# Mixture-of-experts stage in one core's kernel: slots listed for all experts by rounds of eight, in place of an index product for each later item

## The chip, the cores and the metric

The kernel runs on one core of one Trainium2 chip. The metric is the device time of one execution in microseconds, as the median of several runs. A profiled execution gives a page and a trace; the times in them are counted from the start of the span.

## The reference

A block of three residual steps over 512 tokens of width 512 (`x` is 8 x 64 x 512): an attention readout from a long masked context, causal attention in 16 heads, and a mixture of experts. The change touches only the last.

```python
logits = h @ router_w.T                     # 512 tokens, 64 experts
probs = softmax(logits)
top_vals, top_idx = top_k(probs, 8)         # 8 experts for each token
comb[token, top_idx] = top_vals / sum(top_vals)
for each expert e:                          # I = 128 hidden, H = 512
    g, u = split(h @ gate_up_proj[e].T)
    acc += ((silu(g) * u) @ down_proj[e].T) * comb[:, e]
out = x + acc + sigmoid(h @ shared_expert_gate_w.T) * shared(h)
```

With 512 tokens and 8 choices of 64, an expert has 64 tokens on average. Only chosen pairs have a weight that is not zero, so the kernel computes these alone.

## The kernel before

**Items.** An expert's tokens go into `SL` = 112 slots. The loop runs over `PIPED` = 65 items: the 64 experts, and one spare at place `SPARE` = 54 for an expert with more than 112 tokens (`over_e`); a branch ahead of the loop does the case of still more. `item(q, m)` = 16 q + m; `expert(n)` maps items to experts.

**What has to be known of a slot.** Each slot needs two numbers: the token, and the row of the scratch tensor `rows` where its result goes (512 times the rank of this expert among the token's eight, plus the token). `posp` holds, for each token and expert, the place of the token in the expert's list (zero if not chosen). For item n, VectorE compares `posp`'s column with the slot numbers and writes a 128 x (4 x 112) one-hot tile `pick` (`pick_slots`, L1118). TensorE multiplies four pieces of it by `info`, whose three columns carry token and rank (`index_products`, L1129: 4 products with 3 columns, into bank 7). VectorE turns the sums into the integer tile `idx` (`slot_numbers`, L1136).

**An item.** GpSimd gathers the item's rows from `tokens` in HBM by an indirect DMA (L1140) into one of `GB` = 4 buffers. TensorE turns them (`turn`, L1155, 4 transpositions), ScalarE copies them to `slotT` (L1522). TensorE makes gate and up (`gate_up`, L1176: 16 records an item), ScalarE the SiLU (L1512), VectorE `hid` and its high and low parts (L1443 to L1448). The down weights are split likewise (ScalarE L1507, VectorE L1453), TensorE makes three products (`down`, L1183), ScalarE copies the result to `eo` (L1517), and GpSimd scatters it to `rows` (L1145).

**The order in a step.** The order on each engine is written out by hand in a function `step(q, m)`. In the step of item n = 16 q + m:
- TensorE: gate and up of n, down of n - 1, `turn` of n + 2 (after its gather has landed), index product of n + 5 (after `picked`).
- ScalarE: `dn_hi` of n + 1, the SiLU of n, `eo` of n - 1, `slotT` of n + 2.
- VectorE: `hid`, `hid_hi`, `hid_lo` of n, `dn_lo` of n + 1, slot numbers of n + 5, pick of n + 6. In steps 4 to 13 it also does a `weight_part`: ten pieces of the arithmetic for the router's weights.
- ScalarE in the last 16 items: one `diagonal` a step for 16 steps (weights on a diagonal, L1500), which TensorE uses after the loop to add four of the eight ranks.
- GpSimd issues the gather of item n + 6 and then the scatter of item n, in a loop of its own.

`groups(eng, step)` runs the first 16 items and the last as straight code, and the middle 32 in a hardware loop over q on TensorE, ScalarE and VectorE.

**Weights.** SyncE loads 768 KB an item into 16 places. The load of item n is issued once the down product of item n - 16 is done. The last load of these is issued in step 48, so the stage before has loads, gathers and scatters in the 16 DMA engines at once, and the stage after has only gathers and scatters.

**Before the loop.** TensorE transposes the chosen matrix (L1566) into bank 1, from where ScalarE copies it to `chosenT`; it computes places, ranks (L1576) and counts, and does index products for items 0, 1 and 2 between parts of the shared expert's product. From the counts VectorE finds out whether there is overflow, and every engine branches on that. `turn` of item 0 and the picks of items 3 and 4 follow the branch, and `shared_hidden` (L1379) lies between them on VectorE. Constants are made by GpSimd in the attention block before (L713 to L728).

**After the loop.** Each rank's rows are read back (1 MB each) once item 57 + k is stored. TensorE and VectorE add them up with the weights, and the result is written out.

## Time and profile before

| | us |
|---|---|
| median of 3 runs | 401.09 |
| lowest, highest | 399.31, 404.9 |
| the profiled execution | 402.13 |
| its span, first to last instruction | 400.4 |
| TensorE busy | 358.9 (90%) |
| VectorE busy | 221.2 (55%) |
| ScalarE busy | 182.9 (46%) |
| GpSimd busy | 173.3 (43%) |

The expert loop takes the span from about 163 to 376 us. The page's busy shares are averages over the whole span; for the loop one reads busy time by stretches, and then single steps on the timeline of each engine. Idle time in brackets on a timeline's line is what the engine spent before that instruction, with what ended it. Where PE's weight loads (PEld) run beside matmuls, bars of neighbouring groups overlap, so distances between starts are used.

### The profile page before, as it was taken

How to read it: one execution, taken by the hardware profiler on the slowest of the kernel's cores; microseconds unless marked ns; L12 is line 12 of the kernel's file. 1: busy time of each engine (PE TensorE's matmuls, PEld its weight loads, DVE VectorE, ACT ScalarE, POOL GpSimd, SP SyncE). 2: the span in 40 equal slices, each digit the busy share in tenths (PEclk: the TensorE clock that was granted, in tenths of full speed). 3: DMA queues.
4: the chain of work that ended last, by engine and by line, in shares of the span. 5: the costliest groups of instructions: out<-in, count | busy, mean ns of one | idle time of the engine just before them, and what ended most of it. 6: DMA issues, size and time to landing. Idle time of an engine off the chain costs nothing.

```text
span 400.4 us, 9273 instructions
## 1 busy us (share of the span) xinstructions
PE 358.9 (90%) x2995; PEld 275.5 (69%) x2996; DVE 221.2 (55%) x598; ACT 182.9 (46%) x364; POOL 173.3 (43%) x191
## 2 busy tenths in 40 slices
PE   2369686989998998999899999999999999999966
PEld 2266363334547565799789989898999899999522
DVE  3602232201568466669877656655666666664575
ACT  9304045111434417366455655555555566667200
POOL 0767750040000001467656665666566556665300
PEclk9969999999999999999999999999999999999999
DMA  6888656259970940289999999999989862226896
GB/s 232 277 305 242 192 173 203 92 173 416 419 240 3 387 165 28 67 270 316 323 323 335 328 329 311 320 307 323 302 305 320 292 240 82 79 71 194 284 399 225
DMA packets 34990, 99.02 MB, mean 247 GB/s; under 512 B 9449, under 2 KB 9577, under 8 KB 34810
## 3 DMA queue, kind: packets, MB, share of 16 engines
q1 hardware_dynamic: 21978, 77.47, 56.0%
q0 software_dynamic: 12960, 20.89, 15.8%
q8 instruction: 28, 0.46, 0.5%
q14 instruction: 24, 0.20, 0.1%
HBM read 97.61 MB, written 17.01 MB: 286 GB/s over the span
## 4 chain that ended last, share of the span: by engine, by line
PE 24%; DMA 16%; issue 10%; POOL 7%; DVE 3%; ACT 1%; POOLq 1%; DVEq 0%; ACTq 0%
PE bank L1176 14%; DMA gathered<-tokens,idx 10%; POOL rows L1145 4%; PE bank L1183 4%; DMA rows<-eo,idx 4%; POOL gathered L1140 3%; PE bank L1155 3%; DMA places<-rows 2%; PE bank L1129 1%; PE bank L1561 1%; PE bank L1532 1%; DVE idx L1136 0%; DVE hid L1443 0%; ACT sil L1512 0%; DVE dn_lo L1453 0%
## 5 line engine op out<-in xcount | busy, mean ns | idle before, releaser
L1176 PE MATMUL bank<-slotT,places 128*128 128x112 f32 x1008 | 127.2, 279 | 0.4
L1140 POOL DMA_INDIRECT gathered<-tokens,idx x65 | 65.3, 1004 | 130.2 <-DVE idx L1136 103.5
L1176 PEld LDWEIGHTS bank<-slotT,places 128*128 128x128 f32 x1008 | 117.5, 192 | 1.3 <-issue 0.2
L1145 POOL DMA_INDIRECT rows<-eo,idx x65 | 67.9, 1045 | 27.0 <-issue 20.5
L1443 DVE TENSOR_TENSOR hid<-sil,bank 128x112 f32<-128x112 f32 x65 | 17.6, 271 | 66.2 <-ACT sil L1512 66.0
L1517 ACT ACTIVATE eo<-bank 112x512 f32<-112x512 f32 x65 | 38.8, 597 | 26.9 <-PE bank L1183 26.9
L1512 ACT ACTIVATE sil<-bank 128x112 f32<-128x112 f32 x65 | 17.1, 264 | 59.3 <-PE bank L1176 59.3
L1453 DVE TENSOR_TENSOR dn_lo<-places,dn_hi 128x512 fp32r<-128x512 f32 x63 | 43.3, 688 | 0.0
L1155 PEld LDWEIGHTS bank<-ident,gathered 112*128 112x128 f32 x260 | 29.5, 140 | 16.3 <-DMA gathered<-tokens,idx 7.9
L1118 DVE TENSOR_TENSOR pick<-slot,posp 128x448 bf16<-128x448 bf16 x64 | 39.2, 614 | 0.9 <-DVE over_slot L1373 0.9
L1507 ACT ACTIVATE dn_hi<-places 128x512 fp32r<-128x512 f32 x63 | 39.6, 629 | 0.0
L1155 PE MATMUL bank<-ident,gathered 112*128 112x112 f32 x260 | 36.3, 261 | 3.0 <-DMA gathered<-tokens,idx 2.3
L1522 ACT ACTIVATE slotT<-bank 128x448 f32<-128x448 f32 x65 | 35.0, 538 | 6.0 <-PE bank L1155 5.6
L1183 PE MATMUL bank<-dn_hi,hid_hi 128*112 128x512 f32 x65 | 30.2, 464 | 0.5 <-DVE hid_lo L1448 0.5
L878 PE MATMUL bank<-xT,places 128*128 128x512 f32 x64 | 28.2, 594 | 0.0
L1183 PE MATMUL bank<-dn_hi,hid_lo 128*112 128x512 f32 x65 | 25.6, 395 | 0.0
L1183 PE MATMUL bank<-dn_lo,hid_hi 128*112 128x512 f32 x65 | 25.6, 394 | 0.0
L306 POOL DMA_INDIRECT cbuf<-in_ctx_both,ctx_row x16 | 17.2, 1077 | 15.4 <-DVE anyv L473 8.8
L1129 PEld LDWEIGHTS bank<-info,pick 128*112 128x112 bf16 x260 | 22.6, 131 | 1.5 <-DVE pick L1118 0.7
L1129 PE MATMUL bank<-info,pick 128*112 128x3 bf16 (+1 forms) x260 | 22.7, 188 | 0.5 <-DVE pick L1118 0.5
L878 PEld LDWEIGHTS bank<-xT,places 128*128 128x128 f32 x64 | 11.9, 190 | 13.9 <-issue 13.9
L1448 DVE TENSOR_TENSOR hid_lo<-hid,hid_hi 128x112 fp32r<-128x112 f32 x65 | 17.9, 275 | 2.2
(217 smaller groups left out, 473.4 us busy)
## 6 DMA issues: line engine op xcount, KB each, us to landing
places<-in_w_expert SPq DMA_DIRECT2D x63, 768.0 KB, 7.6
places<-rows SPq DMA_DIRECT2D x7, 1024.0 KB, 9.4
cbuf<-in_ctx_both SPq DMA_DIRECT2D x16, 256.0 KB, 4.2
places<-in_ctx_both SPq DMA_DIRECT2D x16, 256.0 KB
places<-in_w_qkv SPq DMA_DIRECT2D x1, 2048.0 KB, 8.4
last<-in_w_expert SPq DMA_DIRECT2D x2, 768.0 KB, 12.7
gathered<-tokens,idx POOLq DMA_INDIRECT x65, 6.2
rows<-eo,idx POOLq DMA_INDIRECT x65, 6.8
```

The lines of the kernel that those rows point to most:

```text
L878: ins = nc.tensor.matmul(bank[:, 4 + n % 2], wqkv_sb[:, k, g * P:(g + 1) * P], xT[:, k], start=(k == 0), stop=(k == KD - 1))
L1118: return nc.vector.tensor_tensor(pick[:, b], slot1[:].unsqueeze(1).broadcast_to([P, NT, SL]), posp[:, :, col].broadcast_to([P, NT, SL]), A ...
L1129: ins = nc.tensor.matmul(bank[0:SL, 7, at:at + NCOL], pick[:, b, t], info[:, t, col].rearrange("p a c -> p (a c)"), start=(t == 0), stop=( ...
L1140: return nc.gpsimd.indirect_dma_start(gathered[0:slots, b], None, tokens, bass.IndirectOffsetOnAxis(ap=idx[0:slots, u, 0:1], axis=0), boun ...
L1145: return nc.gpsimd.indirect_dma_start(rows, bass.IndirectOffsetOnAxis(ap=idx[0:slots, u, 1:2], axis=0), eo[0:slots, b], None, bounds_check ...
L1155: ins = nc.tensor.transpose(bank[:, b, k * SL:(k + 1) * SL], gathered[0:SL, g, k * P:(k + 1) * P], ident[0:SL, 0:SL])
L1176: ins = nc.tensor.matmul(bank[:, 2 + b, half * SL:(half + 1) * SL], gate_w(w, half, k), slotT[:, b, k], start=(k == 0), stop=(k == KD - 1))
L1183: ins = nc.tensor.matmul(bank[0:SL, lead], h[:, b], w[:, d], start=(n == 0), stop=(n == 2))
L1453: nc.vector.tensor_tensor(dn_lo[:, u % DB], down_w(place(q, m + 1)), dn_hi[:, u % DB], ALU.subtract).then_inc(dn_ready, 1)
L1507: nc.scalar.activation(dn_hi[:, u % DB], down_w(place(q, m + 1)), ACT.Copy).then_inc(dn_hi_ready, 1)
L1517: nc.scalar.activation(eo[:, u % EB], bank[0:SL, 4 + u % 2], ACT.Copy).then_inc(eo_ready, 1)
L1522: nc.scalar.activation(slotT[:, u % 2], bank[:, u % 2, 0:KD * SL].rearrange("p (k s) -> p k s", k=KD), ACT.Copy).then_inc(sT_ready, 1)
```

## The change

The slots of all experts are found together. A key is formed for each expert (partition) and token (free dimension), so that larger keys stand for earlier tokens and a token that is not chosen has key zero. One MAX8 over the 512 keys gives the next eight tokens of every expert; MATCH_REPLACE8 puts zeros in their place. Fourteen such rounds (`list_round`) fill 112 slots. They run on VectorE at the end of steps 1, 3, ... 27. In step 28 one transposition brings the list to slots by experts, and four small VectorE operations (`read_lists`) make all slot numbers, `list_idx`. From item 34 on, an item's numbers are copied from there, with no pick and no index product, except for the spare.

The keys need eight small products on TensorE (`key_rows`, `key_steps`), put between the first index product and the shared expert's product, and one VectorE operation (`order_keys`) ahead of `shared_hidden`. They lie in bank 1, so the `turn` of item 1 waits for their reading. Three small constants are made on VectorE in the attention block, which now waits for GpSimd's other constants. `weight_part` goes to steps 48 to 57, the 16 diagonals to steps 58 to 63, three a step. The middle 32 items become straight code on TensorE, ScalarE and VectorE.

```diff
+key_rows = sb("key_rows", [E + 1, E], BF16)
+key_steps = sb("key_steps", [P, P], BF16)
...
-            vec.wait_ge(const, 2)
+            vec.wait_ge(const, 6 + 2 * NT + 3)
+            nc.vector.tensor_scalar(key_rows[0:E], rank_rows[0:E], -1.0, None, ALU.mult).then_inc(cast, 1)
+            nc.vector.tensor_scalar(key_rows[E:E + 1], rank_rows[E:E + 1], -float(TOP * T), None, ALU.mult
+                                    ).then_inc(cast, 1)
+            nc.vector.tensor_scalar(key_steps[:], ident_b[:], -float(TOP), None, ALU.mult).then_inc(cast, 1)
...
+    keys = sbp("keys", [E, 2, T])
+    listed = sbp("listed", [E, SL])
+    found = sbp("found", [SL, E], I32)
+    list_rank = sbp("list_rank", [SL, E], I32)
+    list_idx = sbp("list_idx", [SL, E, 2], I32)
...
-    CHOSEN_T, PLACES, RANKS, COUNTS, ENDS, OVERS = range(1, 7)
+    CHOSEN_T, PLACES, RANKS, COUNTS, KEYS, ENDS, OVERS, LISTS = range(1, 9)
+    KEY_TOP = NONE * TOP
+    list_step = step
+    ROUNDS = SL // 8
+    assert SL % 8 == 0 and T * TOP < KEY_TOP
+    LISTING = 2 * ROUNDS
+    PICKED = LISTING + 6
...
+    def ending(q):
+        return isinstance(q, int) and q == E // GROUP - 1
...
+    def by_pick(n):
+        return n < PICKED or n == SPARE
+    def pick_count(n):
+        return min(n, PICKED)
...
-        with eng.Fori(1, E // GROUP - 1) as q:
+        for q in range(1, E // GROUP - 1):
...
-                at_least(vec, idx_done, n - 1)
+                at_least(vec, idx_done, pick_count(n) - 1)
...
             def number_item(q, m):
-                vec.wait_ge(idx_done, n + 1)
                 at_least(vec, st_e[u % EB], fours(q, m) * 16 - (GROUP // EB - 1) * 16)
-                slot_numbers(u, 0, idx_ready)
+                if by_pick(n):
+                    vec.wait_ge(idx_done, pick_count(n) + 1)
+                    slot_numbers(u, 0, idx_ready)
+                else:
+                    nc.vector.tensor_copy(idx[:, u].unsqueeze(1), list_idx[:, column(vec, q, m)]).then_inc(idx_ready, 1)
+            def order_keys():
+                vec.wait_ge(route_done, KEYS)
+                nc.vector.tensor_tensor(keys[:, 0], bank[0:E, 1], chosenT[0:E].rearrange("e t p -> e (t p)"),
+                                        ALU.mult).then_inc(route_step, 1)
+                vec.wait_ge(route_step, 6)
+            def list_round(i):
+                eight = listed[:, 8 * i:8 * i + 8]
+                nc.vector.max(eight, keys[:, i % 2]).then_inc(list_step, 1)
+                vec.wait_ge(list_step, 2 * NT + 2 * i + 1)
+                nc.vector.match_replace(keys[:, 1 - i % 2], eight, keys[:, i % 2], 0.0).then_inc(list_step, 1)
+                vec.wait_ge(list_step, 2 * NT + 2 * i + 2)
+            def read_lists():
+                base = 2 * NT + 2 * ROUNDS
+                vec.wait_ge(route_done, LISTS)
+                nc.vector.tensor_scalar(found[:], bank[0:SL, 6, 0:E], -1.0, float(KEY_TOP), ALU.mult, ALU.add
+                                        ).then_inc(list_step, 1)
+                vec.wait_ge(list_step, base + 1)
+                nc.vector.tensor_scalar(list_idx[:, :, 0], found[:], 3, None, ALU.logical_shift_right).then_inc(list_step, 1)
+                nc.vector.tensor_scalar(list_rank[:], found[:], 7, 9, ALU.bitwise_and, ALU.logical_shift_left
+                                        ).then_inc(list_step, 1)
+                vec.wait_ge(list_step, base + 3)
+                nc.vector.tensor_tensor(list_idx[:, :, 1], list_idx[:, :, 0], list_rank[:], ALU.add).then_inc(list_step, 1)
+                vec.wait_ge(list_step, base + 4)
...
-            vec.wait_ge(cast, 3)
+            vec.wait_ge(cast, 6)
...
             over_items()
+            order_keys()
             shared_hidden()
             def step(q, m):
...
                 if exists(q, m + 5):
-                if exists(q, m + 6):
+                if exists(q, m + 6) and by_pick(item(q, m + 6)):
-                if first(q) and 4 <= m < 4 + TOP + 2:
-                    weight_part(m - 4)
+                if 0 < item(q, m) < LISTING and item(q, m) % 2:
+                    list_round(item(q, m) // 2)
+                if item(q, m) == LISTING:
+                    read_lists()
+                if ending(q) and 0 <= m < TOP + 2:
+                    weight_part(m)
...
-                if isinstance(q, int) and q == E // GROUP - 1 and m < len(PE_RANKS) * NT:
-                    diagonal(m)
+                if ending(q) and TOP + 2 <= m < GROUP:
+                    for i in range(3 * (m - TOP - 2), min(3 * (m - TOP - 2) + 3, len(PE_RANKS) * NT)):
+                        diagonal(i)
...
-                pe.wait_ge(picked, n + 1)
+                pe.wait_ge(picked, pick_count(n) + 1)
...
             index_item(0, 0)
+            for t in range(NT):
+                nc.tensor.matmul(bank[0:E, 1, t * P:(t + 1) * P], key_rows[:], chosenT[:, t], start=True, stop=False)
+                ins = nc.tensor.matmul(bank[0:E, 1, t * P:(t + 1) * P], info[:, t, :, 0], key_steps[:],
+                                       start=False, stop=True)
+            ins.then_inc(route_done, 1)
...
+                    if first(q) and n == 1:
+                        pe.wait_ge(route_step, 6)
-                if exists(q, m + 5):
+                if item(q, m) == LISTING:
+                    pe.wait_ge(turned_ready, 3)
+                    pe.wait_ge(list_step, 2 * NT + 2 * ROUNDS)
+                    nc.tensor.transpose(bank[0:SL, 6, 0:E], listed[:], ident[0:E, 0:E]).then_inc(route_done, 1)
+                if exists(q, m + 5) and by_pick(item(q, m + 5)):
```

## Rows read from the trace of the kernel before

**Rows 1.** Page, busy time and share of the span, one engine.

```profile
PE 358.9 (90%) x2995; PEld 275.5 (69%) x2996; DVE 221.2 (55%) x598; ACT 182.9 (46%) x364; POOL 173.3 (43%) x191
```

**Rows 2.** Busy time by stretch: us, engines in the header's order, clock, DMA share, GB/s.

```profile
191.79:258.22 66.43, 64.38 (x542) 58.17 (x541) 45.67 (x135) 36.94 (x81) 40.08 (x41) 1.00 0.94 325
...
261.84:325.05 63.21, 62.31 (x514) 56.36 (x513) 38.87 (x115) 34.76 (x76) 38.20 (x38) 1.00 0.91 307
...
325.05:362.69 37.64, 37.64 (x326) 35.12 (x324) 24.08 (x72) 25.20 (x60) 24.53 (x25) 1.00 0.32 94
```

**Rows 3.** Timeline of PE, a step after the loads: start, us, line, operation, count.

```profile
325.05 0.55 PE L1155 MATMUL bank<-ident,gathered 112*128 112x112 f32 x4
...
325.44 0.33 PE L1129 MATMUL bank<-info,pick 128*112 128x3 bf16 x4
...
325.63 2.02 PE L1176 MATMUL bank<-slotT,places 128*128 128x112 f32 x16
...
328.17 0.55 PE L1155 MATMUL bank<-ident,gathered 112*128 112x112 f32 x4
```

**Rows 4.** Timeline of PE, transpositions of the last steps.

```profile
362.69 0.55 PE L1155 MATMUL bank<-ident,gathered 112*128 112x112 f32 x4
...
365.56 0.55 PE L1155 MATMUL bank<-ident,gathered 112*128 112x112 f32 x4
...
368.42 0.55 PE L1155 MATMUL bank<-ident,gathered 112*128 112x112 f32 x4
```

**Rows 5.** Timeline of PE, transpositions while weights load; idle time in brackets.

```profile
261.84 0.55 PE L1155 MATMUL bank<-ident,gathered 112*128 112x112 f32 x4
...
275.25 0.60 PE L1155 MATMUL bank<-ident,gathered 112*128 112x112 f32 x4 [0.47 <-DMA gathered<-tokens,idx]
```

**Rows 6.** Gathers from issue to landing: 200 to 300, 326 to 360, 184 to 200 us.

```profile
gathered<-tokens,idx POOLq DMA_INDIRECT x30, 6.4
...
gathered<-tokens,idx POOLq DMA_INDIRECT x11, 3.2
...
DMA to landing us min/median/max: 7.6/8.4/8.8
```

**Rows 7.** Timeline of PE, DVE and POOL, one step while weights load.

```profile
248.50 0.55 PE L1155 MATMUL bank<-ident,gathered 112*128 112x112 f32 x4
...
248.39 0.27 DVE L1443 TENSOR_TENSOR hid<-sil,bank 128x112 f32<-128x112 f32 x1 [1.03 <-ACT sil L1512]
...
249.87 0.61 DVE L1118 TENSOR_TENSOR pick<-slot,posp 128x448 bf16<-128x448 bf16 x1
...
250.84 1.00 POOL L1140 DMA_INDIRECT gathered<-tokens,idx  x1 [0.78 <-issue]
```

**Rows 8.** Timeline of PE, four small products before the loop.

```profile
154.58 0.38 PE L1566 MATMUL bank<-ident_b,chosen_b 128*64 128x128 bf16 x4 [0.30 <-PEq L681]
...
154.90 0.20 PE L1571 MATMUL bank<-chosen_b,tri_p 128*128 128x64 bf16 x1
```

**Rows 9.** Page, costliest groups: an elementwise product at two widths.

```profile
L1443 DVE TENSOR_TENSOR hid<-sil,bank 128x112 f32<-128x112 f32 x65 | 17.6, 271 | 66.2 <-ACT sil L1512 66.0
...
L1453 DVE TENSOR_TENSOR dn_lo<-places,dn_hi 128x512 fp32r<-128x512 f32 x63 | 43.3, 688 | 0.0
```

**Rows 10.** Timeline of DVE, the first softmax piece.

```profile
98.87 1.22 DVE L743 SCALAR_TENSOR_TENSOR sc<-bank,causal 128x1024 f32<-128x1024 f32 x1 [15.13 <-PE bank L892]
```

**Rows 11.** Lines 792 and 795: duration in ns, min, median, max.

```profile
L792 DVE MAX8 top<-bank x3: 225/226/227, 145.5 to 151.1; 128x8 f32<-128x64 f32 x3
...
L795 DVE MATCH_VALUE_LOAD rest<-top,bank x3: 82/82/82, 145.8 to 151.4; 128x8 f32 x3
L795 DVE MATCH_REPLACE8 rest<-top,bank x3: 214/216/217, 145.9 to 151.5; 128x64 f32<-128x64 f32 x3
```

**Rows 12.** Line 1395, the reduce of a weight part.

```profile
L1395 DVE TENSOR_REDUCE weight<-part_w x8: 421/421/422, 184.8 to 208.5; 128x4 f32<-128x256 f32 x8
```

**Rows 13.** Timeline of ACT, the SiLU of a late step.

```profile
367.93 0.27 ACT L1512 ACTIVATE sil<-bank 128x112 f32<-128x112 f32 x1 [0.33 <-PE bank L1176]
```

## The prediction

> **What bounds the kernel now.** I began with busy shares, then cut the expert part of the span into stretches, and last followed single steps engine by engine. TensorE is busy 90% of the span [rows 1]. The stretches part the expert loop in three [rows 2]: two in which the weight loads run (DMA share 0.94 and 0.91), and one after the last load, where the share is 0.32 and PE is busy for all of its 37.64 us. The granted clock is 1.00 in all three.
>
> After the loads, a step is a pure PE step. From one transposition of gathered rows to the next it takes 3.12 us [rows 3]: transpositions, then 0.39 us later the index products, 0.19 us later the 16 gate and up matmuls (2.02 us), then the down product. The last steps have no index products, since no item stands five ahead. There the same distance is 2.87 and 2.86 us [rows 4]. So an index product costs PE 0.26 us (3.12 less 2.865), which is less than its own bars show, because weights are loaded beside other matmuls. This pair of rows is the price of what the change removes.
>
> While loads run, the pace is set by more than PE. From the transposition at 261.84 to the one at 325.05 there are 19 steps [rows 3, 5], so 63.21 / 19 = 3.33 us a step, 0.21 over PE's 3.12; at 275.25 PE sits idle until gathered rows land. A gather lands in 6.4 us (median of 30) beside the weight loads, against 3.2 us once the loads are over; between 184 and 200 us gathers took up to 8.8 [rows 6]. How much can a gather take? Transposition at 248.50, gather issued at 250.84, which is 2.34 later; its rows are used three steps on, so the slack is 3 x 3.12 - 2.34 = 7.02 us [rows 7]. Medians are just inside it, the long ones outside.
>
> **The change, part by part.**
>
> Index products leave. They vanish for items 34 to 64 but the spare (54): 30 steps at 0.26 us, 7.8 us if PE set every one. 11 of them (steps 48 and 50 to 59) come after the loads: 11 x 0.26 = 2.9 us gained. POOL does not stop that: it is busy 24.53 us in the 12 steps of that stretch [rows 2], 2.04 a step against 2.87, and with 3.2 us of latency [rows 6] a gather is in time.
>
> The other 19 (steps 29 to 47) lie in the load stage. There a shorter step has less slack: 3 x 2.86 - 2.34 = 6.24 us, below the median of 6.4. The step then ends with the gather. Bounds: 0 gained if the DMA engines are what paces it, 19 x 0.26 = 4.9 if latency stays away. DMA is busy 0.91 of 3.33 us here [rows 2], 3.03 us of work a step. At the 0.94 that the first stretch reached, a step would take 3.22, and 19 x 0.11 = 2.0 us would be gained. I take that: steps that were slow for a gather stay so, and steps that ran at 3.12 gain only until the queues have filled.
>
> Keys on PE. Eight small bf16 products go in before the shared product. Four such of 128 columns begin at 154.58 and the next group at 154.90, 0.32 us [rows 8], so 0.64. They delay the second index product, and with it the counts, the branch of every engine and the loop's start. No cover: +0.64.
>
> Keys on DVE. One tensor_tensor of 64x512 before the shared hidden product; a 512 wide one takes 0.69, some 0.6 from start to start [rows 9]. The pick of item 4 stands behind it and PE waits for that pick; the second transposition waits for it as well. +0.6, no cover. Together +1.24 at the start, ends 0.6 and 1.4.
>
> Constants. VectorE now waits for all of GpSimd's constants and makes three small ones. It then has 15.13 us of idle time before the first softmax [rows 10], and three instructions are below 1 us. Nothing; without that cover about 1 us.
>
> Rounds. In each odd step from 1 to 27 (14 of them) one MAX8, one MATCH_VALUE_LOAD and one MATCH_REPLACE8 run over 512 keys. The trace has them at 64 only: 0.226, 0.082 and 0.216 us [rows 11]. Widths: a tensor_tensor goes from 0.271 (112 wide) to 0.688 (512 wide), 1.04 ns an element [rows 9]. 448 more elements add 0.47 to MAX8 and to MATCH_REPLACE8, so a round is 0.70 + 0.08 + 0.69, with its waits 1.5 us, for which I take the width rule as the nearest row. Ends: 0.6 (no growth) and 3.7 (MAX8 and MATCH_REPLACE8 grow eightfold). VectorE waits 1.03 us a step for ScalarE [rows 7], and the round comes last in its step: it overruns by 0.5. The next hid is 0.5 late, which the 2.02 us of the next gate and up group hides [rows 3]; a pick is 0.5 late, hidden likewise. The index numbers of that step are late too, and behind them the gather: its slack falls from 7.02 to 6.5 in 13 even steps. That is within the spread of latencies. Bounds: 0, and 13 x 0.5 = 6.5. After a late gather the two behind it, issued earlier, have slack again, and where DMA paces the stage a later issue only trades places in the queue; I take 0.8.
>
> Weight parts. Eight of the ten carry a pair, the reduce 0.42 us of it and the product as long [rows 12]; they leave steps 4 to 13 and go to steps 48 to 57, where VectorE no longer has picks. I cost them at nothing in either place: the stretch that holds five of the pairs ran at 66.43 / 20 = 3.32 us a step, the one without at 3.33 [rows 2]. The diagonals on ScalarE go from one a step to three in steps 58 to 63. A step there has 0.33 us idle before the SiLU [rows 13] and other waits for PE, two more diagonals need 0.6; hid is at most 0.3 late, under the same cover. 0, without it 6 x 0.3.
>
> Reading the lists. One transposition, four small instructions, once, in step 28: 0.1. Index numbers become a copy in the same place of VectorE's program; nothing. TensorE, ScalarE and VectorE run two rounds of the loop as straight code: the first stretch, whose first eight steps are straight code, is no slower than the second, all looped (3.32 and 3.33 us), so 0, at worst 1 us.
>
> The tail. The reads of finished rows start once item 57 is stored; the items behind it come up to 0.26 us closer together for three steps, and the reads crowd by as much. +0.3, ends 0 and 0.8.
>
> **Sum:** 1.24 + 0.8 + 0.1 + 0.3 - 2.0 - 2.9 = -2.46. The profiled execution took 402.13 us (span 400.4), so 399.7; it is 1.04 above the median of 401.09, so as a median 398.6. Adding the gains' and costs' own bounds near the values taken, this case spans 396.6 to 400.8.
>
> **Rivals.**
>
> A. Latency does not grow when loads come faster. Then the load stage gives most of 4.9 (say 4.7), rounds cost nothing: 1.24 + 0.1 + 0.3 - 4.7 - 2.9 = -6.0, 395.1. For it: in stretches of several steps gathers kept up at 3.12 us. Against: the latency was 3.2 us without loads, 6.4 with them, and 8.4 (median) between 184 and 200 us. The Trainium skill (DMA: Bandwidth & Descriptors, Queues, rings and completion order) says that a DMA engine takes turns between queue rows packet by packet. By that rule a gather waits for one load packet at each turn however many loads lie behind, latency saturates, and this rival's time results. The trace agrees only in that loads and gathers both keep landing; the growth up to 8.8 speaks against it. Chance 0.18.
>
> B. The late index numbers cost in full. Place: VectorE's end of odd steps, 1 to 27; price up to 0.5 in each of 13 even steps. At 0.4: 5.2 in place of 0.8, so -2.46 + 4.4 = +1.9, 403.0, slower than before. It decides from 0.8 + 2.46 = 3.3 us on, 0.25 a step, that is if more than half of those gathers land past 6.5 us. For: medians of 6.4 to 8.4. Against: VectorE had pairs of 0.42 us in eight early steps, and their stretch was no slower than the other. Chance 0.20.
>
> C. The round scales with width: 3.7 us, with 2 x 2.09 of other work 7.9 in two steps that PE does in 6.24. 14 x 1.65 = 23 us more, about 422. Against: the elementwise rows. Chance 0.03.
>
> **How the numbers follow.** The forecast has 0.57, A 0.18, B 0.20, C 0.03, others 0.02. Predicted 398.6. The range reaches to A and B: 395.1 to 402.8, and leaves out some 2 in 10. Two per cent, what counts as a difference, is 8.0 us. Under 393.1 only a bettered A: 0.03. Over 409.1 C and a piece of B with a dearer round: 0.04. Within: 0.93.
>
> **What would show it.** Steps after the last load at 2.86 to 2.88 us; the 19 before at 3.2 to 3.25, gathers near 6.5 to 7; MAX8 of 512 near 0.7; the first gate and up group 1.2 us later than before; the first step of the loop to step 28 no more than 1 us longer. I am wrong if the stage with loads runs below 3.1, or if steps 1 to 28 stretch by more than 3 us.

## The result, and the profile after

The changed kernel took 399.07 us (median of 20 runs, 395.04 to 404.15); the kernel before, run beside it, took 400.85 us (20 runs). The ratio is 0.9933, with a 95% interval of 0.9907 to 0.9959: 2.7 us less, between 1.6 and 3.7, and inside the two per cent that count as no change. The ratios, here and below, compare only executions within about 1.5% of the fastest of the same kernel, while the medians are over all of them (here they differ by 1.8 us). The forecast was 398.6.

The profiled execution took 399.79 us with a span of 398.1, against 402.13 and 400.4 before. I cut both spans at the same events, from the start of one group of matmuls to the start of another:

| stretch | before, us | after, us | after less before |
|---|---|---|---|
| start of the span to the first index product | 157.08 | 155.12 | -1.96 |
| to the first gate and up group | 7.87 | 9.06 | +1.19 |
| on to item 2's transposition | 1.85 | 2.68 | +0.83 |
| 29 steps, to item 31's transposition | 95.03 | 96.49 | +1.46 |
| 19 steps, to item 50's, weights still loading | 63.22 | 62.07 | -1.15 |
| 12 steps, to item 62's, loads over | 37.64 | 34.74 | -2.90 |
| from there to the end | 37.69 | 37.89 | +0.20 |

The first row is not the change's doing. Of the change only the three small constants lie there; VectorE makes them and still stands idle for 10.69 us before the first softmax piece (15.13 in [rows 10]), so PE's work was not held up by them:

```profile
83.55 1.75 DVE L735 TENSOR_SCALAR key_rows<-rank_rows 64x64 bf16<-64x64 bf16 x1 [5.77 <-POOL ident_b L728]
...
96.92 1.23 DVE L749 SCALAR_TENSOR_TENSOR sc<-bank,causal 128x1024 f32<-128x1024 f32 x1 [10.69 <-PE bank L898]
```

Over all profiled executions below that stretch took 154.9 to 160.1 us, and the lowest two values are one with the constants and one without. So of the 2.3 us between the two spans 1.96 are not the change's; the other rows add up to -0.37 us only.

The page's first part, the busy time of PE, with the row that answers to [rows 1]:

```profile
PE 353.0 (89%) x2884; PEld 267.6 (67%) x2885; DVE 226.4 (57%) x618; ACT 183.7 (46%) x364; POOL 176.2 (44%) x191
```

PE has 111 matmuls fewer and is busy 5.9 us less, DVE 5.2 us more. Next the stretches of the changed kernel, in the columns of [rows 2]: start and end, length, then busy time of PE, PEld, DVE, ACT and POOL, granted clock, DMA share, GB/s. The first is the 29 steps, the second the 19, the third the 12; the last two lie around the first gate and up group, at 164.18.

```profile
166.86:263.35 96.49, 94.43 (x786) 86.39 (x785) 78.64 (x220) 52.91 (x116) 58.42 (x56) 0.97 0.88 301
263.35:325.42 62.07, 57.52 (x438) 49.45 (x438) 28.52 (x97) 36.01 (x77) 39.84 (x40) 1.00 0.92 320
325.42:360.16 34.74, 34.74 (x280) 32.28 (x281) 25.66 (x85) 23.33 (x54) 25.33 (x24) 1.00 0.32 95
161.00:164.20 3.20, 1.78 (x18) 1.31 (x17) 2.87 (x6) 1.99 (x4) 0.00 (x1) 1.00 0.16 44
164.20:168.00 3.80, 3.80 (x28) 3.80 (x26) 1.50 (x6) 0.54 (x3) 2.10 (x2) 0.62 0.22 59
```

In the 19 steps PE was busy 57.52 of 62.07 us where before it was busy 62.31 of 63.21: 4.8 us of work went and 3.6 us of idle time came. In the 12 steps PE is busy all the time, before and after, and they are 2.90 us shorter. A step there looks so on PE's timeline (start, us, line, operation), the answer to [rows 3]:

```profile
334.34 0.55 PE L1182 MATMUL bank<-ident,gathered 112*128 112x112 f32 x4
...
334.73 1.95 PE L1203 MATMUL bank<-slotT,places 128*128 128x112 f32 x16
...
337.22 0.55 PE L1182 MATMUL bank<-ident,gathered 112*128 112x112 f32 x4
```

The gate and up matmuls follow the transpositions after 0.39 us, where the index products stood before, and the step is 2.88 us.

The start, on PE's timeline of the changed kernel; what is in brackets is PE's idle time and what ended it:

```profile
155.12 0.32 PE L1156 MATMUL bank<-info,pick 128*112 128x3 bf16 x4
155.38 0.24 PE L1654 MATMUL bank<-chosenT,key_rows 65*64 65x128 bf16 x1
...
155.96 1.12 PE L1597 MATMUL bank<-xT,wsh_sb 128*128 128x512 f32 x2
...
162.66 0.57 PE L1182 MATMUL bank<-ident,gathered 112*128 112x112 f32 x4 [0.32 <-DVE keys L1374]
...
163.95 0.37 PE L1156 MATMUL bank<-info,pick 128*112 128x3 bf16 x4 [0.72 <-DVE pick L1145]
164.18 2.89 PE L1203 MATMUL bank<-slotT,places 128*128 128x112 f32 x16
...
166.86 0.95 PE L1182 MATMUL bank<-ident,gathered 112*128 112x112 f32 x4
...
191.54 0.60 PE L1182 MATMUL bank<-ident,gathered 112*128 112x112 f32 x4 [1.85 <-DMA gathered<-tokens,idx]
192.16 3.50 PE L1203 MATMUL bank<-slotT,places 128*128 128x112 f32 x16
```

The key products hold the shared product back by 0.58 us (155.38 to 155.96). The second transposition waits for the keys on DVE, the index product behind it 0.72 us for the pick that stands behind them. Then something appears that the prediction had not: the 16 matmuls of 2.02 us take 2.89 and 3.50. The granted clock fell to half, 2.4 to 1.2 GHz, from 165.1 to 168.5 and again from 192.4 to 195.8 us; before the first fall PE had been busy 1.78 of 3.20 us, before the second it had stood 1.85 us idle for a gather. That this idle time made it fall is not shown: six other executions below have the same start, with PE busy for about 1.8 of the same 3.2 us, and the clock stayed at 2.4 GHz behind it.

Last the rounds, in the groups of DVE from 170 to 260 us (count, busy us, mean ns, idle before) and, below the line of dots, on its timeline:

```profile
L1381 DVE MAX8 listed<-keys 64x8 f32<-64x512 f32 x14 | 9.5, 678 | 0.0
L1383 DVE MATCH_REPLACE8 keys<-listed,keys 64x512 f32<-64x512 f32 x14 | 9.4, 668 | 0.0
L1383 DVE MATCH_VALUE_LOAD keys<-listed,keys 64x8 f32 x14 | 1.2, 83 | 0.5
...
172.61 0.68 DVE L1381 MAX8 listed<-keys 64x8 f32<-64x512 f32 x1
...
173.40 0.67 DVE L1383 MATCH_REPLACE8 keys<-listed,keys 64x512 f32<-64x512 f32 x1
174.10 0.27 DVE L1503 TENSOR_TENSOR hid<-sil,bank 128x112 f32<-128x112 f32 x1
```

A round is 0.68, 0.08 and 0.67 us, eight times the width of [rows 11] at three times the price. Hid follows it with nothing in brackets: it was due while the round ran, as forecast.

### The profile page after: what moved, and what is told of

It reads as the page before. It is cut to its first block, busy times and chain, and to the rows that moved or that the text cites. A ratio compares the mean times of both kernels' runs of the same rounds, so it can differ in the third digit from the quotient of the medians.

```text
span 398.1 us, 8574 instructions
## 1 busy us (share of the span) xinstructions
PE 353.0 (89%) x2884; PEld 267.6 (67%) x2885; DVE 226.4 (57%) x618; ACT 183.7 (46%) x364; POOL 176.2 (44%) x191
## 4 chain that ended last, share of the span: by engine, by line
PE 33%; DMA 17%; issue 5%; DVE 3%; POOL 2%; ACT 1%; POOLq 0%; DVEq 0%
PE bank L1203 19%; DMA gathered<-tokens,idx 12%; PE bank L1210 6%; PE bank L1182 4%; DMA rows<-eo,idx 3%; DMA places<-rows 2%; PE bank L1156 1%; DVE dn_lo L1513 1%; PE bank L1626 1%; POOL rows L1172 1%; POOL gathered L1167 1%; PE bank L1597 1%; DVE hid L1503 0%; ACT sil L1576 0%; DVE hid_hi L1506 0%
## 5 line engine op out<-in xcount | busy, mean ns | idle before, releaser
L1203 PEld LDWEIGHTS bank<-slotT,places 128*128 128x128 f32 x1008 | 120.0, 195 | 0.0
L1172 POOL DMA_INDIRECT rows<-eo,idx x65 | 71.1, 1094 | 26.7 <-issue 17.9
L1182 PE MATMUL bank<-ident,gathered 112*128 112x112 f32 x260 | 37.2, 266 | 7.3 <-DMA gathered<-tokens,idx 6.3
L1586 ACT ACTIVATE slotT<-bank 128x448 f32<-128x448 f32 x65 | 35.1, 540 | 11.1 <-PE bank L1182 10.7
L1145 DVE TENSOR_TENSOR pick<-slot,posp 128x448 bf16<-128x448 bf16 x34 | 20.8, 614 | 0.9 <-DVE over_slot L1432 0.9
L308 POOL DMA_INDIRECT places<-in_ctx_both,ctx_row x16 | 16.0, 1000 | 5.6 <-issue 4.6
L1626 PE MATMUL bank<-places,xT 128*128 128x512 f32 x32 | 14.7, 602 | 4.0 <-DMA places<-rows 4.0
```

The source lines that it names most:

```text
L308: nc.gpsimd.indirect_dma_start(cbuf[j % 2][:, half, c, part * D:(part + 1) * D], None, ctx_rows, bass.IndirectOffsetOnAxis(ap=ctx_row[:, p ...
L1145: return nc.vector.tensor_tensor(pick[:, b], slot1[:].unsqueeze(1).broadcast_to([P, NT, SL]), posp[:, :, col].broadcast_to([P, NT, SL]), A ...
L1172: return nc.gpsimd.indirect_dma_start(rows, bass.IndirectOffsetOnAxis(ap=idx[0:slots, u, 1:2], axis=0), eo[0:slots, b], None, bounds_check ...
L1182: ins = nc.tensor.transpose(bank[:, b, k * SL:(k + 1) * SL], gathered[0:SL, g, k * P:(k + 1) * P], ident[0:SL, 0:SL])
L1203: ins = nc.tensor.matmul(bank[:, 2 + b, half * SL:(half + 1) * SL], gate_w(w, half, k), slotT[:, b, k], start=(k == 0), stop=(k == KD - 1))
L1586: nc.scalar.activation(slotT[:, u % 2], bank[:, u % 2, 0:KD * SL].rearrange("p (k s) -> p k s", k=KD), ACT.Copy).then_inc(sT_ready, 1)
```

## The experiments

The theory to be tested: the start costs 1.2 us for the keys, the rounds are hidden, the gain after the loads is PE's, and what is missing in the 19 steps is paced by the DMA engines. The rivals: latency does not grow, and the load stage gives nearly all (A), the rounds or their late gathers cost in full (B, C), and two of my own from the result: the straight code gains by itself, and the fallen clock is a regular price of the start. Stretches are read from one profiled execution of each kernel.

**Straight code alone** (`unroll_only`), on the kernel before:

```diff
-                with eng.Fori(1, E // GROUP - 1) as q:
+                for q in range(1, E // GROUP - 1):
```

> The kernel before, with the middle 32 items as straight code on TensorE, ScalarE and VectorE and nothing else. Theory: straight code is neither better nor worse, ratio to before 1.000 (within 0.3%), 37.6 us for the twelve steps after the last load as before. Rival: fetching more code beside busy DMA engines costs, some 0.1 us a step in 32 steps, ratio 1.008.

Measured 400.86 us (12 runs) beside 402.17: ratio 0.9979 (0.9940 to 1.0018). The 29 steps took 93.45 us, the 19 steps 62.41, the 12 steps 37.81. So straight code is worth nothing that a timing can show. But its interval overlaps those of the changed kernel (0.9907 to 0.9959, and 0.9939 to 0.9998 below), and this one execution without a loop has 29 steps 1.6 us and 19 steps 0.8 us below those with one. A difference of 1.6 us in a stretch is not yet the change, and with the loads as they are no timing parts the whole change from its straight code. The pair with small loads below does.

**Rounds alone** (`rounds_only`): the changed kernel makes the lists and uses none.

```diff
             def by_pick(n):
-                return n < PICKED or n == SPARE
+                return True
             def pick_count(n):
-                return min(n, PICKED)
+                return n
```

> The changed kernel with all its costs (keys, rounds, list, straight code, moved weight parts and diagonals), but every item still gets its slot numbers by pick and index product; the list is made and not used. Theory: +1.2 us at the start, +0.8 to 1.5 in steps 1 to 28, nothing later: ratio 1.005 to 1.007; the twelve steps after the last load take 37.6 us as before. Rival B: late index numbers cost up to 0.5 us in each even step: ratio 1.016. Rival: rounds are free, only the start costs: ratio 1.003. The changed kernel less this one is what the missing index products give: forecast 4.9 us, rival A 7.6.

Measured 402.78 us (12 runs), ratio 1.0013 (0.9976 to 1.0051). Its 29 and its 19 steps:

```profile
168.96:262.93 93.97, 91.85 (x786) 84.03 (x785) 79.75 (x221) 52.74 (x116) 58.94 (x57) 1.00 0.91 309
262.93:325.33 62.40, 60.96 (x515) 54.59 (x514) 39.32 (x116) 35.17 (x77) 38.64 (x39) 1.00 0.92 318
```

DVE is busy 79.75 us in the 29 steps with the rounds in them, and the length is 93.97 against 93.45 without. That is 0.5 us for 14 rounds and the reading of the lists, in one execution of each, where rival B wanted 5.2. Rival C also falls, by the 678 ns of MAX8. The start is 9.05 us, as in the changed kernel, so the cost of the start belongs to the keys. What remains, with picks and index products kept, is a kernel that no timing tells from the one before: the gain is theirs. I had expected a ratio of 1.005 to 1.007 and 4.9 us between this kernel and the changed one. The ratio came out below that, and 1.0013 less the changed kernel's two ratios is 3.2 and 1.8 us. Its 12 steps took 38.43 us where I expected 37.6; all of the excess lies in the first two of them, of 3.30 and 3.96 us, and its cause stays open.

**Keys late** (`keys_late`): the changed kernel with the key products and `order_keys` at the end of step 0.

```diff
                     index_item(0, 0)
-                    for t in range(NT): ... key products ...
                     shared(1, 0)
...
-                    order_keys()
                     shared_hidden()
...
                             index_item(q, m + 5)
+                        if item(q, m) == 0: ... key products, in bank 6 ...
...
+                        if item(q, m) == 0:
+                            order_keys()
```

> The changed kernel with the eight key products on TensorE and the keys' operation on VectorE moved from before the loop to the end of step 0, in bank 6, and no wait in the transposition of item 1. Theory: the start gets its 1.24 us back, from the first index product to the first gate and up group 7.9 us in place of 9.06, and TensorE no longer idles there, so that its granted clock does not fall to 0.5 just behind it as it did at 165.1 us in the changed kernel (which cost another 1 to 2 us there). Ratio to before 0.987 to 0.990. Rival: the start is set by the first gathers and the branch, not by these operations: no gain over the changed kernel, 0.993.

Measured 399.41 us (12 runs), ratio 0.9952 (0.9920 to 0.9984). The start went back to 7.87 us to the hundredth, so the 1.19 us are the keys', shown by undoing them. The wait for the pick there:

```profile
167.72 0.37 PE L1156 MATMUL bank<-info,pick 128*112 128x3 bf16 x4 [0.46 <-DVE pick L1145]
167.95 2.02 PE L1203 MATMUL bank<-slotT,places 128*128 128x112 f32 x16
```

The pick wait was 0.46 us in the kernel before too. A timing can't show the 1.19 us: 0.9952 lies between 0.9933 and 0.9969, the two timings of the changed kernel, and my 0.987 to 0.990 was missed. The granted clock did not fall behind this start, but it did not in six of seven executions with the keys there either, so this run says nothing on why it falls.

**Numbers a step earlier** (`ahead`): the gathers of listed items leave one step sooner, which a copy makes possible and an index product did not.

```diff
-                        if exists(q, m + 5):
+                        if exists(q, m + 5) and (n + 5 < PICKED or n + 5 == SPARE):
                             number_item(q, m + 5)
+                        if n + 5 == SPARE:
+                            number_item(q, m + 6)
+                        if n > LISTING and n + 5 != SPARE and n + 6 != SPARE and exists(q, m + 6):
+                            number_item(q, m + 6)
...
                             read_lists()
+                            number_item(q, m + 6)
```

> The changed kernel with the slot numbers of listed items (34 on, but the spare) copied one step earlier, so that GpSimd can issue their gathers up to one step earlier. Theory: the load stage is paced by the latency of the gather; with about 9 us of slack in place of 6.3 the waits for gathers end from step 29 on, the 19 steps fall from 62.1 us to 19 x 2.9 = 55, and loads may land later without harm: ratio 0.976 to 0.980. Rival, DMA throughput: the engines are busy 0.92 of 3.27 us, 3.0 a step, so no less than 57 us, latency grows by what is given, ratio 0.983 to 0.993. In both the twelve steps after the loads stay 34.7.

Measured 397.35 us (6 runs), ratio 0.9818 (0.9759 to 0.9877), which rests on three of the six; the medians' own ratio is 0.988. In the profiled execution, which took 401.39 us, the 19 steps did not shorten:

```profile
264.44:326.46 62.02, 57.43 (x438) 49.38 (x437) 28.44 (x99) 36.31 (x77) 39.74 (x41) 1.00 0.92 320
```

62.02 us, 0.92 and 320 GB/s are the figures of the changed kernel, 62.07, 0.92 and 320. The DMA issues of `ahead` from 270 to 320 us (count, KB, median us from issue to landing), and the smallest, median and largest time of its gathers:

```profile
gathered<-tokens,idx POOLq DMA_INDIRECT x16, 10.0
...
places<-in_w_expert SPq DMA_DIRECT2D x16, 768.0 KB, 8.1
...
DMA to landing us min/median/max: 8.8/10.0/11.7
```

The same of the changed kernel:

```profile
gathered<-tokens,idx POOLq DMA_INDIRECT x16, 7.5
...
places<-in_w_expert SPq DMA_DIRECT2D x16, 768.0 KB, 7.7
...
DMA to landing us min/median/max: 6.4/7.5/8.8
```

Up to one step (2.9 us) more of slack, and the gathers took 2.5 us longer. In the kernel before, those of the same 50 us took 6.9 us (median). So the latency did not saturate where [rows 6] had its longest, 8.8 us: here the longest is 11.7. The Trainium skill (DMA: Bandwidth & Descriptors, Queues, rings and completion order) has the engines take turns between queue rows; the extra wait need not contradict it, since a gather may also wait behind others of its own row, which was not tried. But the trace disagrees with the saturation that I worked out from it.

The timing leaves a question open: the interval of 0.9759 to 0.9877 lies wholly below the changed kernel's. The three executions that it rests on took 392.39 to 395.76 us, the profiled one 401.39, so where those gained, and whether their 19 steps were shorter, no trace shows. The 12 steps took 35.70 us, not the 34.7 that I expected.

**The changed kernel again** (`after_again`), no edit, in another group of runs, to see what repeats.

> The changed kernel as it is, as the partner of the three beside it on the same chip. Ratio to before 0.993, as in its own 20 runs.

Measured 399.42 us (12 runs) beside 401.10: ratio 0.9969 (0.9939 to 0.9998). To item 2's transposition 10.91 us, not 11.74, with the clock at 2.4 GHz there and through the loop; 29 steps 95.01, 19 steps 61.69, 12 steps 36.23. So the start repeats (9.06 us) and the clock's fall does not. And the 12 steps gave only 1.41 us, not 2.90; in `keys_late` they took 36.31, in `ahead` 35.70, so the full 2.90 came in one of four executions. The PE timeline of `after_again` says why:

```profile
329.26 0.60 PE L1182 MATMUL bank<-ident,gathered 112*128 112x112 f32 x4 [0.52 <-DMA gathered<-tokens,idx]
...
333.22 0.55 PE L1182 MATMUL bank<-ident,gathered 112*128 112x112 f32 x4
...
336.09 0.55 PE L1182 MATMUL bank<-ident,gathered 112*128 112x112 f32 x4
```

The first two steps still have gathers that were issued beside loads: 3.61 us from 325.65 to 329.26, then 3.96. From 333.22 on a step is 2.87. I had counted eleven steps as PE's; depending on the gathers that the stage opens with, it is nine or eleven.

**Loads paced** on the kernel before in straight code (`before_spread`), on the changed one (`after_spread`) and on `keys_late` (`keys_late_spread`). In all three the load of an item waits for up to nine more finished items, later loads for more, so that the loads spread over the steps that had none:

```diff
-                        sp.wait_ge(eo_done, item(q, m) - GROUP + 1)
+                        late = (item(q, m) - GROUP) * 9 // 46
+                        sp.wait_ge(eo_done, item(q, m) - GROUP + 1 + late)
```

> The kernel before with straight code, and with the weight loads issued at a slower pace: the load of item n waits for up to nine more items to be done (none more for item 16, nine for item 62), so that the loads run on to step 56 and not 48. Theory (the DMA engines pace the loop while weights load, at some 3.0 us of work a step): work of 2.3 us a load then comes every 1.2 steps, DMA share near 0.85, gathers land in 4 to 6 us, steps take 3.12 us all along: the 48 steps from item 2's transposition to item 50's take 150 us in place of 158, ratio 0.98. Rival (the gather's latency beside any load paces it, however dense they are): no change, 1.00. Rival: loads come too late: slower.

> The changed kernel with the same slower pace of loads. Theory: steps at 3.12 us to step 28 and 2.87 from 29 on, so the 19 steps take 54.5 to 57 us in place of 62, and the change is now worth its full 30 x 0.26 less 1.24 us, 6.5 us between this kernel and the one before with spread loads (against 1.7 to 2.7 between the two kernels as they were). Ratio to before 0.962 to 0.968. Rival (something else than loads caps the later steps, such as VectorE, GpSimd or ScalarE): the difference between the two with spread loads stays at 2 to 3 us.

> The same with the keys made at the end of step 0 and not before the loop. Theory: another 1.2 us less, 0.959 to 0.965. Rival: in the loop the eight products cost what they did before it, no difference.

Measured 396.80 us (6 runs), ratio 0.9896 (0.9858 to 0.9934), then 398.72 (12 runs), 0.9937 (0.9897 to 0.9977), then 398.25 (6 runs), 0.9895 (0.9842 to 0.9949). All three miss the ratios that I expected. Pacing alone, on the kernel before, is worth at least as much as the whole change. The 19 steps of `before_spread`:

```profile
257.09:317.25 60.16, 59.82 (x515) 55.26 (x514) 38.73 (x115) 34.66 (x76) 41.55 (x39) 1.00 0.82 282
```

and of `after_spread`:

```profile
259.39:317.39 58.00, 55.37 (x438) 50.29 (x437) 29.16 (x96) 34.92 (x76) 40.56 (x39) 1.00 0.85 289
```

With the DMA share down from 0.91 to 0.82 the kernel before does its 19 steps in 3.17 us each, near PE's 3.12 (all 48 steps took 152.67 us, I had expected 150). The changed one gains 2.16 us on it, less than half of 4.9: gathers of up to 7.8 us still come too late now and then. I had expected 6.5 us between the two kernels when paced, and none shows: spans of 392.4 and 392.8, intervals that overlap. A miss, and the stretches show how it comes about: -2.15 in the 19 steps, but +1.19 in the start, +1.00 in the 29 steps, and 37.45 against 37.48 in the 12 steps, where loads now run and the 2.9 us no longer appear. PE is busy for all of the 12 steps in `before_spread` and idle for 1.85 us of them in `after_spread`: moving the loads moved the wait for gathers into the steps that had been PE's. In `keys_late_spread` the 12 steps took 39.10 us.

**Loads made small** (`before_tiny`, `after_tiny`): the kernel before in straight code and the changed one, with nearly all weight traffic of the loop gone. A load brings 64 columns and leaves out the others, so later items compute with old weights.

```diff
-                        sp.dma_start(place(q, m), w_expert[e].rearrange("a p n -> p (a n)")
+                        sp.dma_start(place(q, m)[:, 0:64], w_expert[e].rearrange("a p n -> p (a n)")[:, 0:64]
```

> The kernel before with straight code; of the 47 expert weights that are loaded inside the loop only the first 64 columns are (32 KB in place of 768 KB), so later items compute with old weights. Theory: without the loads every step is bound by TensorE: 29 steps from item 2's transposition to item 31's 90.5 us (95.0 before), the next 19 59.3 (63.2 before), gathers land in 3 to 4 us. Rival (gathers are slow by themselves, for instance against the scatters): no more than 1 us less.

> The changed kernel with the same small loads (later items compute with old weights). Theory: the first 29 steps take 90.5 us, exactly as in the kernel before with small loads, since late slot numbers cost nothing when gathers land early; the next 19 take 19 x 2.87 = 54.5, so that the whole 4.9 us is there which the loads hid. Rival (VectorE's rounds delay TensorE itself): 29 steps take 92 us or more. Rival (another engine caps the step): 19 steps above 56.

Measured 393.51 us, ratio 0.9805 (0.9733 to 0.9878), and 387.96, ratio 0.9667 (0.9595 to 0.9739), with two executions of each that differ by 0.6 us at most. Both are straight code, and here the change is worth 5.5 us or 1.4% rather than 0.7. The 29 and the 19 steps of `before_tiny`:

```profile
166.60:257.17 90.57, 90.57 (x786) 84.56 (x785) 66.68 (x199) 52.41 (x116) 58.73 (x57) 1.00 0.35 98
257.17:316.52 59.35, 59.35 (x514) 55.39 (x513) 38.67 (x115) 34.49 (x76) 46.41 (x39) 1.00 0.31 84
```

The 29, the 19 and the 12 of `after_tiny`:

```profile
168.22:259.12 90.90, 90.90 (x786) 84.74 (x785) 79.12 (x220) 52.44 (x116) 59.32 (x57) 1.00 0.35 98
259.12:313.59 54.47, 54.47 (x439) 50.61 (x437) 29.33 (x96) 34.47 (x76) 41.37 (x39) 1.00 0.33 92
313.59:348.24 34.65, 34.65 (x281) 32.21 (x280) 26.11 (x86) 23.29 (x54) 26.68 (x25) 1.00 0.31 89
```

PE is busy for every microsecond of all five, so this is the change as PE alone sees it. 59.35 less 54.47 is 4.88 us, and 19 x 0.26 is 4.9: the price of an index product is right and it comes back in full when gathers land in time (median 3.2 us here). The 29 steps cost 0.33 us more, all of it in step 28, which is 3.46 us long where the others are 3.12:

```profile
255.66 0.55 PE L1182 MATMUL bank<-ident,gathered 112*128 112x112 f32 x4
256.14 0.27 PE L1701 MATMUL bank<-ident,listed 64*112 64x64 f32 x1
...
259.12 0.55 PE L1182 MATMUL bank<-ident,gathered 112*128 112x112 f32 x4
```

That is the reading of the lists. Fourteen rounds together cost nothing when gathers land early.

**Both remedies** (`spread_ahead`), and with the keys late as well (`late_spread_ahead`); the edits are those above.

> The changed kernel with the weight loads at the slower pace and the listed items' slot numbers copied one step earlier. Theory: the spread leaves latencies up to 8 us now and then; with some 9 us of slack these no longer stop TensorE. The 19 steps take 54.5 to 55.5 us (58.0 with the spread alone, 62.0 with the earlier numbers alone), the next twelve 34.5 to 35. Ratio to before 0.975 to 0.98. Rival (earlier gathers only lengthen their latency, as with unspread loads): 58, ratio as with the spread alone.

> The same with the keys made at the end of step 0. Theory: the first gate and up group 7.87 us after the first index product (9.06 in the changed kernel), ratio 0.972 to 0.977. Rival: no difference to the kernel beside it.

Measured 392.51 us (7 runs), ratio 0.9629 (0.9556 to 0.9702), which rests on three of the seven, and 391.57 us (6 runs), ratio 0.9760 (0.9701 to 0.9818), which rests on all six. By the medians the two are 0.977 and 0.974, so neither is shown to be the faster. In `spread_ahead` the 19 steps took 56.13 us and the 12 steps 35.26, a little over what I expected. The start of `late_spread_ahead` is 7.87 us, as expected. The three stretches of `late_spread_ahead`:

```profile
166.22:261.08 94.86, 92.50 (x795) 84.84 (x794) 79.85 (x222) 52.75 (x116) 58.66 (x57) 1.00 0.83 277
261.08:316.46 55.38, 55.20 (x439) 50.31 (x437) 28.74 (x96) 34.71 (x76) 40.51 (x40) 1.00 0.89 306
316.46:352.33 35.87, 35.37 (x281) 32.36 (x280) 25.21 (x85) 23.37 (x54) 24.57 (x24) 1.00 0.77 258
```

The 19 steps are 55.38 us, 6.7 below the changed kernel: PE is nearly never idle, at a DMA share of 0.89. Its gathers have a median of 7.7 us, well inside the slack with a step more. Neither remedy alone did this in its profiled execution: with slack but no pacing the latency grew to 10.0 us, with pacing but no slack gathers of 7 to 8 us were too late. `late_spread_ahead` beats both kernels: by 9.6 us (its ratio times 401.88) the kernel before, and its interval lies wholly below the changed kernel's 0.9907 to 0.9959.

## Why the prediction was right

**The sum was right, 398.6 against 399.07, and so was its sign.** That the two agree to half a microsecond is in part luck: the change itself is known only as 1.6 to 3.7 us, the same kernel timed again gave 1.2, and terms that were off in size made up for each other. By its terms:

- **Start, +1.24.** Measured +1.19, in every profiled execution with the keys there, and undone by moving them: shown.
- **Rounds, +0.8.** MAX8 0.678 us where 0.70 was forecast, MATCH_REPLACE8 0.668 for 0.69, 0.083 for the value load. The cost was 0 without loads; with them `rounds_only` is 0.5 over `unroll_only`, the reading of the lists included, in a stretch that differs by 1.6 us between two executions with no rounds. That agrees with a cost below 1 us and not with B's 5.2; it does not fix the 0.8. The changed kernel's own 29 steps are 1.46 longer than before, where I had put at most 1, at half clock in two places; in `after_again` they are 0.02 shorter.
- **Reading the lists, +0.1.** Measured 0.34, three times as much: of no consequence. I had given transposition and waits a round 0.1, where the transposition's bar alone is 0.27.
- **Load stage, -2.0.** Measured -1.15 and -1.53 against the kernel before, and only -0.34 and -0.72 against its straight code. The term was right in kind, too large in size. It took 3.22 us a step from the DMA share of 0.94 that another stretch had reached; these steps ran at 0.92 and 0.93, 3.27 and 3.25 us, and gathers of a median of 7.5 us (forecast: 6.5 to 7) set the end of many of them. That the traffic beside them paces these steps is shown by taking the load away (4.88 us appear) and by pacing it (2.16 us appear); giving slack alone brought nothing in the one execution profiled.
- **After the loads, -2.9.** Measured -2.90 in one execution, -1.41 in the next, -2.84 between the two kernels with small loads. That the first met the term to the hundredth is luck. The price of 0.26 us a step is right; how many of the steps are PE's depends on the last gathers issued beside loads, which I had not put down as a bound.
- **Tail, +0.3.** Measured +0.20 and -0.75: not told from the spread of that stretch, 35.1 to 38.3 us over all kernels.
- **Constants, nothing.** Right, but by the cover: one of the three instructions took 1.75 us where all were put below 1, and VectorE's idle time before the softmax took it up.
- **Weight parts, copies: nothing.** Nothing in the traces speaks against it; they were not tried one by one.

With the terms of `after_again`, 1.19 - 0.02 - 1.53 - 1.41 - 0.75 = -2.5; with those of the first profiled execution the same sum is -0.4, with the fallen clock in it; the timings say -2.7 and -1.2. Against the one execution in straight code both are slower from the first index product on, by 3.9 and 1.8 us. Single profiled executions price the terms and do not prove the total. Rival A stood at 395.1 and fails on its main term: it wanted 4.7 us in the load stage, which gave 1.15 and 1.53. Rival B at 403.0 fails on the 29 steps, and C on MAX8 (its own sum gives about 421, not 422). What the prediction had wrongly left out is the granted clock. It fell after the start in one of the seven profiled executions that have this start, and cost 0.83 us there and an unknown part of the 1.46. Why it falls in a given run, and whether the keys have a part in it, stays open.

## What to carry to other kernels

Price an operation by two steps, one with it and one without, taken from a stretch in which one engine does all; that gave 0.26 us, which the small loads bore out (4.88 us in 19 steps), where the bars said 0.33. Then ask stretch by stretch whether that engine still sets the pace once it is faster: work taken from PE where transfers set the pace came back to a third at most. Here nearly all of it came back when the transfers were spread and the dependent ones issued earlier, both together; each alone turned, in the executions profiled, into a longer latency or into a wait elsewhere. And where a change is worth less than 1%, take several profiled executions of each kernel: stretches of the same instructions differed by as much.

## What the runs showed of the hardware

- A gather's time from issue to landing follows how much else is on its way: 3.2 us (median) with small loads or none, 7.5 beside the weight loads, 10.0 when each gather was issued up to a step earlier at the same total rate (320 GB/s both times), at most 11.7.
- In the loop the granted clock fell to 1.2 GHz for 3.4 us at a time, twice in one execution; in six others with the same start it stayed at 2.4 up to item 62's transposition.
- Before the loop, nearly the same instructions took from 154.9 to 160.1 us, twice the change's whole effect: a span alone could not have shown it. The granted clock goes with it. Between 30 us and the first index product it was at 1.2 GHz for 3.4 us in five executions (154.9 to 157.1 us), for 6.8 in seven (156.4 to 159.2) and for 10.2 in two (159.3 and 160.1). Whether the low clock makes the stretch long, or both come from something else, is not shown.
- The issue of a scatter on POOL takes 0.97 us, and at times half as much again, with small VectorE work inside it. An instance from the changed kernel's timeline of POOL and DVE:

```profile
295.96 0.97 POOL L1172 DMA_INDIRECT rows<-eo,idx  x1 [0.30 <-issue]
...
302.68 1.47 POOL L1172 DMA_INDIRECT rows<-eo,idx  x1 [0.30 <-issue]
...
303.23 0.16 DVE L1369 COPY idx<-list_idx 112x2 int32<-112x2 int32 x1
```

Which instruction does it was not tried; POOL had idle time in each step, and no time hung on it.
